# A Perceiver layer on one core: the late ternary weight chunks turned by VectorE instead of TensorE

### What does this kernel compute?

```python
def _ternary_weight(w, group_size):           # group_size 64
    wb = w.astype(jnp.bfloat16)
    wg = wb.reshape(-1, group_size)
    scale = jnp.clip(jnp.mean(jnp.abs(wg), axis=-1, keepdims=True), 1e-08, None)
    q = jnp.clip(jnp.round(wg / scale), -1.0, 1.0)
    qs = (q * scale).reshape(w.shape).astype(w.dtype)
    return w + jax.lax.stop_gradient(qs - w)

x = x + _L0_xattn_ref(_layernorm(x), ctx_512, ...)
x = x + _L0_attn_ref(_layernorm(x), ...)
# feed-forward, W_fc 4096 x 1024, W_proj 1024 x 4096
w1 = _ternary_weight(W_fc, 64)
h = jnp.square(jax.nn.relu(jnp.einsum('bsd,hd->bsh', _layernorm(x), w1)))
hn = _rms_norm(h)
w2 = _ternary_weight(W_proj, 64)
x = x + jnp.einsum('bsh,dh->bsd', hn, w2)
```

### What was edited?

Chunks 37 to 63 (`TURNED_HERE` = `made_in(32) - 1` = 37) are no longer transposed by TensorE. VectorE transposes blocks of 32 by 32, with two adjacent bf16 values taken as one f32 element, in one instruction per chunk that is placed behind the quantising of the next chunk; it writes `paired`, two buffers of their own. ScalarE reads the two halves of each pair from there with a stride (`weigh_ternary`) instead of reading PSUM. For this the W_proj pieces of these chunks are loaded in four DMAs, which place 32 x 256 pieces so that the block transposes give a whole one, up to an order of the columns: block k, partition n holds column 8n + k. The rows of W_fc are loaded in the same order (row 8n + k of each 1024), and the chunks 32 to 36, still turned by TensorE, take columns with stride 8.

```diff
+        paired = [at(f"paired{u}", WB + 4096 + 2048 * u, [P, KD // 2, P], F32) for u in range(2)]
...
+        tern_turned, tern_weighed = sem("tern_turned"), sem("tern_weighed")
...
+        TURNED_HERE = made_in(HB) - 1
+        BLOCK = 32
+        QUAD = P // BLOCK
+
+        def wf_loads(c):
+            late = max(0, (c - TURNED_HERE) // 2 + 1)
+            return 16 * (c // 2 + 1) + 16 * (QUAD - 1) * late
+
+        def by_blocks(c):
+            pairs = wb[c % 3][:, :].bitcast(F32)
+            return pairs.rearrange("p (a n k) -> p k a n", a=QUAD, k=KD // 2)
+
+        def columns(c, m):
+            return wb[c % 3][:, :].rearrange("p (n k) -> p k n", k=KD)[:, m]
...
 # TensorE, ternary_transposes(c)
-                turned_in[c] = transpose_group([wb[c % 3][:, m * P:(m + 1) * P] for m in range(KD)], identb,
-                                               lambda t: t[:, :].bitcast(BF16))
+                turned_in[c] = transpose_group([wb[c % 3][:, m * P:(m + 1) * P] if c < HB else columns(c, m)
+                                                for m in range(KD)], identb, lambda t: t[:, :].bitcast(BF16))
...
 # TensorE, second_pass
-                    if i % 4 == 3:
-                        ternary_transposes(made_in(c + i // 4) - 1)
...
 # sync, load_wf(c)
-                load_w(wf[c % 2][:, :], rows_of(w1, c) if c < HB else
-                       w2[cols(2 * d2 + q % 2), q // 2 * D:(q // 2 + 1) * D], wf_in[c % 2])
+                if c < HB:
+                    rows = w1.rearrange("(q n k) d -> q k n d", q=Q, k=KD)[c // KD, c % KD]
+                    sp.dma_start(wf[c % 2][:, :], rows).then_inc(wf_in[c % 2], 16)
+                elif c < TURNED_HERE:
+                    load_w(wf[c % 2][:, :], w2[cols(2 * d2 + q % 2), q // 2 * D:(q // 2 + 1) * D], wf_in[c % 2])
+                else:
+                    for b in range(QUAD):
+                        row = (2 * d2 + q % 2) * P + b * BLOCK
+                        part = w2[row:row + BLOCK, q // 2 * D:(q // 2 + 1) * D].rearrange("o (a f) -> a o f", a=QUAD)
+                        load_w(wf[c % 2][:, cols(b, D // QUAD)], part, wf_in[c % 2])
...
 # sync, keep_ternary(c)
-                b, n = turned_in[c]
-                sp.wait_ge(tr_free[b], n)
+                if c < TURNED_HERE:
+                    b, n = turned_in[c]
+                    sp.wait_ge(tr_free[b], n)
+                else:
+                    sp.wait_ge(tern_weighed, c - TURNED_HERE + 1)
...
 # ScalarE
+            def weigh_ternary(c):
+
+                if c >= CHUNKS:
+                    return
+                act.wait_ge(tern_turned, c - TURNED_HERE + 1)
+                act.wait_ge(tern_stored[c % 2], 16 * (c // 2))
+                for k in range(KD):
+                    blk = (c - HB) % Q * KD + k
+                    src = paired[c % 2][:, k // 2, :].bitcast(BF16).rearrange("p (n two) -> p two n", two=2)[:, k % 2]
+                    last = nc.scalar.activation(turned[c % 2][:, k, :], src, ACT.Copy,
+                                                scale=up2[:, blk:blk + 1])
+                last.then_inc(tern_weighed, 1)
...
             for c in range(HB, CHUNKS):
                 made = made_in(c)
                 to_bf16(made + 1)
-                take_ternary(made - 1)
+                weigh_ternary(made - 1)
...
 # VectorE
+            def turn_ternary(c):
+
+                if c >= CHUNKS:
+                    return
+                dve.wait_ge(tern_ready, c + 1)
+                if c == TURNED_HERE:
+                    dve.wait_ge(sq_ready, HB - 1)
+                wait_if(dve, tern_weighed, c - TURNED_HERE - 1)
+                nc.vector.transpose(paired[c % 2][:, :, :].rearrange("p k (a n) -> p k a n", a=QUAD),
+                                    by_blocks(c)).then_inc(tern_turned, 1)
...
                 if made < CHUNKS:
                     quantise(made, made % 2, False)
+                turn_ternary(made - 1)
```

More of the change, by code:

```diff
@@ L1322, in to_bf16 @@
                     return
-                act.wait_ge(wf_in[c % 2], 16 * (c // 2 + 1))
+                act.wait_ge(wf_in[c % 2], wf_loads(c))
                 nc.scalar.activation(wb[c % 3][:, :], wf[c % 2][:, :], ACT.Copy).then_inc(wb_ready, 1)
```

### What does the profiler show before the change?

One profiled execution on the slowest core, in us unless ns is written; L12 is line 12 of the kernel. 1 busy time (PEld: TensorE's weight loads), 2 busy tenths in 40 slices (PEclk: granted clock), 3 DMA queues, 4 the chain that ended last, 5 costly groups with the idle time before them and its releaser, 6 DMA issues.

```text
span 992.8 us, 20672 instructions
## 1 busy us (share of the span) xinstructions
PE 976.2 (98%) x8762; PEld 693.2 (70%) x8762; DVE 682.8 (69%) x1137; ACT 517.8 (52%) x892; POOL 264.4 (27%) x136
## 2 busy tenths in 40 slices
PE   7999999899999999999999999999999999999998
PEld 6666666588985555589885444444447999999987
DVE  6636553744474999869988999999977664565501
ACT  4777766321224455532328787788887434434410
POOL 2100000000028011001244556556665322322200
PEclk9999999999999999999999999999999999999999
DMA  9335331211112432232334334334235545546431
GB/s 283 110 133 193 122 113 50 85 44 44 44 43 81 123 100 84 77 106 86 96 139 181 111 123 138 130 107 125 96 122 187 183 136 192 184 146 214 133 112 43
DMA packets 66555, 119.56 MB, mean 120 GB/s; under 512 B 5728, under 2 KB 35424, under 8 KB 66336
## 3 DMA queue, kind: packets, MB, share of 16 engines
q1 hardware_dynamic: 66464, 118.25, 36.5%
HBM read 92.80 MB, written 25.17 MB: 119 GB/s over the span
## 4 chain that ended last, share of the span: by engine, by line
PE 88%; DVE 7%; issue 3%; ACT 1%; POOL 1%; DMA 0%; DVEq 0%; SPq 0%; POOLq 0%
PE pj L905 23%; PE pj L854 22%; PE pj L446 19%; PE pj L678 11%; PE tr L413 6%; PE pj L488 2%; PE sc L536 2%; PE sc L510 2%; DVE xs L1830 1%; PE sc L433 1%; DVE wb L1781 1%; DVE gsum L1778 1%; POOL xnat L355 1%; DVE stats L1836 1%; DMA xs<-in_x 0%
## 5 line engine op out<-in xcount | busy, mean ns | idle before, releaser
L905 PE MATMUL pj<-ternP,hsplit 128*128 128x256 bf16 x2048 | 228.2, 273 | 0.0
L378 POOL TENSOR_TENSOR wb<-wb,gscale 128x1024 bf16<-128x1024 bf16 x64 | 124.1, 1938 | 372.0 <-DVE wb L1783 372.0
L905 PEld LDWEIGHTS pj<-ternP,hsplit 128*128 128x128 f16 x2048 | 199.1, 98 | 22.7
L678 PE MATMUL pj<-owt,ot_hi 128*128 128x256 f16 x1024 | 169.8, 273 | 0.6 <-DVE xs L1830 0.6
L854 PE MATMUL pj<-xf_lo,ternP 128*128 128x512 f16 x512 | 155.1, 380 | 0.0
L854 PE MATMUL pj<-xf_hi,ternP 128*128 128x512 f16 x512 | 155.0, 379 | 0.0
L446 PE MATMUL pj<-xt_hi,wboth 128*128 128x512 f16 x512 | 148.2, 380 | 0.8 <-DVE xt_lo L1506 0.6
L678 PE MATMUL pj<-owt,ot_lo 128*128 128x256 f16 x512 | 139.7, 273 | 0.0
L1339 ACT ACTIVATE turned<-tr,up 128x128 bf16<-128x128 bf16 x256 | 69.3, 382 | 98.8 <-PE tr L413 98.8
L1778 DVE TENSOR_REDUCE gsum<-wb 128x16 f32<-128x1024 bf16 x64 | 77.6, 1213 | 45.9 <-ACT wb L1324 45.7
L678 PEld LDWEIGHTS pj<-owt,ot_hi 128*128 128x128 f16 x1024 | 99.1, 98 | 12.6 <-issue 0.6
(11 more groups left out here) (186 smaller groups left out, 1347.7 us busy)
## 6 DMA issues: line engine op xcount, KB each, us to landing
wf<-in_L_ffn_W_fc SPq DMA_DIRECT2D x32, 512.0 KB, 3.9
ternary_kept<-turned SPq DMA_DIRECT2D x64, 256.0 KB, 2.0
ternP<-ternary_kept SPq DMA_DIRECT2D x64, 256.0 KB, 2.9
wf<-in_L_ffn_W_proj SPq DMA_DIRECT2D x32, 512.0 KB, 4.7
scan<-in_L_attn_w_qkv SPq DMA_DIRECT2D x9, 512.0 KB, 5.3
xs<-in_x SPq DMA_DIRECT2D x8, 512.0 KB, 11.4
wnat<-in_L_xattn_Wq SPq DMA_DIRECT2D x8, 512.0 KB, 3.7
scan<-in_L_xattn_Wout SPq DMA_DIRECT2D x8, 512.0 KB, 6.1
```

The source lines that it names most:

```text
L378: nc.gpsimd.tensor_tensor(part, part, gscale[u][:, :].unsqueeze(2).to_broadcast([P, GR, GROUP]), ALU.mult).then_inc(tern_ready, 1)
L678: last = nc.tensor.matmul(part, ot[op][:, k, i * P:(i + 1) * P], owt[pair][:, :, wp, k, :], start=(k == 0 and op == wp and i % 2 == 0), st ...
L905: last = nc.tensor.matmul(pj[s][n][:, (i % 2) * WIDE:(i % 2 + 1) * WIDE], hsplit[:, blk, part, i * P:(i + 1) * P], ternP[c // 2 % 2][:, :, ...
```

### How fast was the old version?

| what | us |
|---|---|
| three runs | 995.1, 995.23, 995.54 |
| the profiled execution, whole time | 994.81 |
| its span in the profile | 992.8 |
| TensorE matmuls busy | 976.2 (98%) |
| TensorE weight loads busy | 693.2 (70%) |
| VectorE busy | 682.8 (69%) |
| ScalarE busy | 517.8 (52%) |
| GpSimd busy | 264.4 (27%) |

### What was expected?

TensorE was taken to set the second pass's time; 995.2 less 12.0 us of transposes gave 983.2 us, with added work elsewhere fitting or hidden. The range was 982.2 to 986.5 us.

### Faster or slower?

New time over old: 1.0057, so slower.

| | median us | lowest to highest | runs |
|---|---|---|---|
| before | 995.16 | 994.82 to 995.54 | 8 |
| after | 1001.82 | 997.9 to 1002.71 | 8 |

The ratio is 1.0057 (95% interval 1.0043 to 1.0072): the kernel became slower. The profiled execution of after took 998.64 us with a span of 996.5 us, so it is one of the quicker ones; what the slower ones did beyond it no trace shows.

A forecast was written before the change was run, and what follows sets the result against it.

The forecast's parts named there:

- the gain: Second pass: 27 groups of eight transposes leave TensorE, period 7.435 to about 6.99 us, 12.0 us less, all on the path.
- One block transpose: VectorE, per late chunk: one added transpose of 512 four-byte elements, 0.6 to 1.3 us; all its work 5.1 us at most.
- ScalarE's eight copies: ScalarE, per late chunk: the eight scaled copies only change their source.
- the strided columns: TensorE's transposes of chunks 32 to 36: even doubling 0.445 us five times adds 2.2 us.
- The feared loss through W_fc rows taken eight apart: First pass: late W_fc loads costing 0.6 us over 24 chunks return 14.4 us, giving 997.6 us; slower overall had chance 0.03.
- The step that failed: Late chunks' four-piece weight load: may land a few microseconds later, hidden because converted chunks are needed several periods after being made.
- one more microsecond of VectorE's work: Before the additions for tiles 6 and 7: fits, as the next product needs them some 10.5 us after its start.

### Why was the prediction wrong?

**The cause.** The forecast was 983.2 us; 1001.82 us were measured against 995.16 us before. The cause is the load of the late W_proj chunks. Its four DMAs had an index of length 4 outermost, and the trace shows such loads at 90 to 98 GB/s with two tenths of the sixteen DMA engines' time busy, where all the engines together reach 361 to 401 GB/s: a quarter, as much as four of them would carry. The chunks came so late that TensorE's matmuls of the second pass waited 11.5 us, where they had waited for nothing. With the row index put outermost instead, in four DMAs of the same bytes and the same 1 KB rows, the kernel took 984.8 us and those waits were 0.4 us. With the plain load of before in one DMA it took 983.46 us, and with one DMA of 4 KB rows but again an index of 4 outermost 1005.21 us.

The Trainium skill states the rule in "DMA: Bandwidth & Descriptors", section "Why a DMA increments its semaphore by 16 and not by 1": the descriptor generator looks at the slowest dimension of each side that isn't 1, and uses the largest number of engines up to 16 that divides both. By this rule, an index of 4 against 128 partitions gives 4 engines, and with the rows outermost 32 against 32 partitions gives 16. The trace agrees: 90 to 98 GB/s are a quarter of 361 to 401.

**What was right: the gain.** Taking 27 groups of eight transposes off TensorE was to give 27 x 0.445 = 12.0 us, all of it on the path. With the plain load alone put back the kernel took 983.46 us, 11.6 us less than the 995.06 us of before measured beside it. So the gain is real, as long as the supply of chunks keeps up.

**What was right: VectorE.** One block transpose was estimated at 0.6 to 1.3 us; it takes 1.10 us. With the plain load TensorE waited for VectorE nowhere. In the kernel as changed it waits four times for VectorE's additions, 1.9 us in all; with the rows outermost it never does. ScalarE's eight copies went from 2.17 to 2.44 us, which the prediction took as unchanged; that lengthens the supply's loop by 0.27 us.

**What was right: the strided columns and the first pass.** The groups for the last chunks that TensorE still turns went from 0.45 to 0.50 us in the chain of waits; double was allowed for. The feared loss through W_fc rows taken eight apart did not come: between 550 and 600 us VectorE is busy for 48.30 us after and 48.29 before, and TensorE throughout in both.

**The step that failed.** The prediction gave the load no term in its sum. It said of the load in four pieces that it "may land a few microseconds later; a converted chunk is needed several periods after it is made, so this should be hidden". The lateness came about as said: 9.4 us and more from the first issue to landing, against 4.7 before. That it would be hidden was wrong. A lead of chunks made ahead hides one delay, but not a lower rate. And the load's landing time lies in a loop that sets the rate: the sync queue issues the raw load of chunk n only after the store of chunk n - 4; ScalarE makes the copies for that store only after the cast of chunk n - 2; and this cast waits for the load of chunk n - 2. So one turn makes two chunks. Apart from the load it takes some 4.8 us (14.2 us from store to store, less 1.77 us of issues and 7.65 us to landing). With before's 4.7 us from issue to landing, an estimate of the same loop is 9.5 us, well under the 13.98 us that TensorE would want. (Measured with the rows outermost, the copies of two chunks were 11.7 us apart between 790.88 and 814.36 us, as ScalarE also waited for VectorE's transposes there; that too is under 13.98.) This is the slack that hid the loop. In the kernel as changed, ten turns average 15.27 us. The same loads, with 4 outermost, put into the kernel before, with TensorE's transposes kept, made ten turns of 15.03 us against a period of 14.87 us; TensorE kept that period from 769 to 934 us. That kernel took 998.73 us; of the 3.0 us by which its profiled span was longer than before's, 2.55 were lost at the start of the pass.

**The books for the profiled execution.** Less 12.0 us, before's 994.81 us would be 982.8; after's was 998.64 us, so 15.8 us came back. Of these, 11.5 us are waits of the second pass's matmuls, 9.3 of them for ring loads and 1.9 for VectorE's additions, which had fallen behind the late chunks. With the row index outermost no wait for additions is left. So the prediction's judgement that one more microsecond of VectorE's work fits ahead of the additions was sound. Each of twelve restarts of the matmuls costs some 0.15 us beside the wait (128 matmuls alone take 14.13 us, in an unbroken row 13.98), together 1.8 us. About 1.5 us are TensorE's clock: 256 matmuls after the longest wait took 29.77 us, and its granted clock averaged 0.75 from 875 to 880 us; the next 256 took 28.32. The second pass starts 0.9 us later (752.84 against 751.95 us), 0.24 of which is already in the waits. That makes 15.5 us. The median of the eight runs is 3.2 us above this execution (1001.82 - 998.64), and where these went no trace shows.

### What carries over to other kernels?

Before you call a later arrival hidden, follow the transfer round: find what must have happened before it is issued, and whether that waits for an earlier transfer of the same kind. If it does, the time to landing is part of a period. Where that is longer than the consumer's, a lead of finished chunks only puts the waits off (15.27 against 13.98 us here); where it is hardly longer, the lead covers it (15.03 against 14.87). And when a load is cut or reordered, look at the length of the outermost index on both sides: here an outermost index of 4 left the sixteen DMA engines at two tenths and 98 GB/s, and with the rows outermost as many pieces of the same size landed in a median of 3.7 us each and cost the kernel next to nothing.

### What did the runs show of the hardware?

- The loads with 4 outermost did not gain from longer rows: one DMA of 4 KB rows ran at about 100 GB/s just like four of 1 KB rows, some 25 GB/s for each of four engines. Where the engines were busy throughout, 361 to 401 GB/s are 23 to 25 for each of sixteen. With the rows outermost, traffic that was mostly these 1 KB rows reached less, 221 to 279 GB/s at seven to nine tenths busy (855.75 to 858 us of that kernel), so four times the engines gave some 2.5 times the rate; why was not followed up.
- One VectorE instruction transposed 128 x 512 f32 elements, read with a stride of 16 bytes, in 1.10 us, and so gave a whole 128 x 1024 bf16 chunk in pairs. A TensorE weight load whose columns stand 16 bytes apart took 147 ns against 98.
- After the wait of 3.77 us that ended at 873.66 us TensorE's granted clock averaged 0.75 between 875 and 880 us, between its levels of 1.2 GHz (0.5) and 2.4 GHz (1.0), and was 1.00 again from 880 us; no stretch of before's second pass up to 950 us is below 1.00. In this view (windows, busy us by engine, clock, DMA share, GB/s) it reads:

```profile
870.00:875.00 5.00, 1.34 (x9) 1.07 (x10) 3.20 (x5) 3.39 (x9) 0.00 (x0) 0.91 0.29 105
875.00:880.00 5.00, 5.00 (x36) 4.02 (x35) 3.08 (x8) 1.10 (x2) 1.90 (x1) 0.75 0.35 126
880.00:885.00 5.00, 5.00 (x48) 4.49 (x47) 4.83 (x8) 2.36 (x9) 1.04 (x1) 1.00 0.50 174
```

In the middle window TensorE is busy for all 5 us and gets 36 matmuls done where the next has 48: busy time alone does not show a lowered clock.
